# A transformer block on one core: where the last terms of the second MLP matmul are placed among the attention score tiles

**Profiler page.** One profiled execution on the slowest core, in us unless ns is written; L12 is line 12 of the kernel. 1 busy time (PEld: TensorE's weight loads), 2 busy tenths in 40 slices (PEclk: granted clock), 3 DMA queues, 4 the chain that ended last, 5 costly groups with the idle time before them and its releaser, 6 DMA issues.

```text
span 2121.5 us, 25778 instructions
## 1 busy us (share of the span) xinstructions
PE 2022.9 (95%) x9184; PEld 1323.7 (62%) x9184; DVE 1168.8 (55%) x1672; ACT 1506.8 (71%) x2222; POOL 481.1 (23%) x377
## 2 busy tenths in 40 slices
PE   7898988999999999999999999999999999998999
PEld 6544536476674747657575765747567574655887
DVE  5857738277382637658364474827628272555224
ACT  4888887778586777878768486878848577587322
POOL 2231110132212104063120302252221210232220
PEclk9999997899999999999999999999999999999999
DMA  5623200362302105053230303118030310404111
GB/s 175 182 73 80 60 29 1 71 172 78 94 12 67 58 21 151 22 136 133 75 91 22 104 21 87 65 68 222 22 99 9 77 46 21 134 24 102 60 40 59
DMA packets 65131, 162.53 MB, mean 77 GB/s; under 512 B 9429, under 2 KB 12005, under 8 KB 62215
## 3 DMA queue, kind: packets, MB, share of 16 engines
q1 hardware_dynamic: 65034, 161.26, 27.0%
HBM read 94.99 MB, written 14.70 MB: 52 GB/s over the span
## 4 chain that ended last, share of the span: by engine, by line
PE 73%; DVE 13%; ACT 8%; issue 4%; DMA 1%; SPq 1%; ACTq 0%; DVEq 0%
PE pair L1706 12%; PE tail L1605 12%; PE tail L1456 9%; DVE neg_max L1299 8%; PE pair L1413 8%; PE tail L1413 7%; PE pair L1690 6%; PE pair L1436 6%; PE pair L1456 4%; ACT pair L976 4%; PE pair L1481 3%; ACT probs L993 2%; PE tail L1436 2%; DVE attn_acc L1184 1%; PE pair L1397 1%
## 5 line engine op out<-in xcount | busy, mean ns | idle before, releaser
L1299 DVE TENSOR_REDUCE neg_max<-pair 128x1 f32<-128x1024 f32 x512 | 605.4, 1218 | 43.4 <-PE pair L1690 41.3
L976 ACT ACTIVATE pair<-pair,neg_max 128x1024 f32<-128x1024 f32 x512 | 557.4, 1089 | 91.9 <-DVE neg_max L1299 88.7
L993 ACT ACTIVATE probs<-pair 128x1024 f32<-128x1024 f32 x512 | 494.7, 1023 | 77.3 <-PE pair L1706 54.4
L1690 PE MATMUL pair<-k_st,q_st 97*128 97x512 f32 x896 | 292.8, 409 | 20.1 <-ACT pair L976 19.1
L1706 PE MATMUL pair<-q_st,k_st 99*128 99x512 f32 x896 | 277.6, 422 | 8.7 <-ACT pair L976 5.6
L1605 PE MATMUL tail<-probs,v_tok 128*32 128x512 f32 x2048 | 269.4, 604 | 5.0 <-ACT probs L993 5.0
L670 POOL TENSOR_TENSOR w_lo<-w_in,w_hi 128x512 fp32r<-128x512 f32 x128 | 162.4, 1288 | 480.3 <-ACT w_hi L884 287.4
L1706 PEld LDWEIGHTS pair<-q_st,k_st 99*128 99x128 f32 x896 | 149.9, 188 | 191.9 <-ACT probs L993 140.3
L1690 PEld LDWEIGHTS pair<-k_st,q_st 97*128 97x128 f32 x896 | 162.0, 190 | 94.1 <-ACT pair L976 56.0
L685 POOL TENSOR_TENSOR qkv_lo<-qkv_in,qkv_hi 128x512 fp32r<-128x512 f32 x48 | 61.5, 1300 | 679.3 <-DVE qkv_hi L1144 548.7
L1341 DVE TENSOR_TENSOR attn_ch<-tail,den_bc 128x512 f32<-128x512 f32 x32 | 22.1, 692 | 333.3 <-PE tail L1605 332.7
(11 more groups left out here) (158 smaller groups left out, 3305.9 us busy)
## 6 DMA issues: line engine op xcount, KB each, us to landing
w_in<-in_wfc SPq DMA_DIRECT2D x16, 1026.0 KB, 5.0
w_in<-in_wfc SPq DMA_DIRECT2D x64, 256.0 KB, 3.0
q_st<-q_hi SPq DMA_DIRECT2D x112, 128.0 KB, 2.4
k_st<-k_hi SPq DMA_DIRECT2D x112, 128.0 KB, 2.4
qkv_in<-in_wqkv SPq DMA_DIRECT2D x16, 769.5 KB, 4.5
attn_acc<-in_x SPq DMA_DIRECT2D x4, 2048.0 KB, 8.3
mlp_acc<-in_fc_b SPq DMA_DIRECT2D x4, 2048.0 KB, 15.9
q_st<-q_lo SPq DMA_DIRECT2D x56, 128.0 KB, 2.3
```

The source lines that it names most:

```text
L976: nc.scalar.activation(dst[:, :], dst[:, :], ACT.Exp, bias=neg_max[:, t:t + 1], accum_out=den[:, t:t + 1]).then_inc(exp_done, 1)
L993: nc.scalar.activation(probs[:, (kt % 2) * HG + h, :], place(units, "key", j)[:, :], ACT.Exp).then_inc(exp_done, 1)
L1299: nc.vector.tensor_reduce(neg_max[:, t:t + 1], place(units, "score", t)[:, :], AX_X, ALU.max, negate=True).then_inc(neg_max_ready, 1)
L1690: last = nc.tensor.matmul(dst[:, half * N:(half + 1) * N], stacks(n)[0][0:MAX_ROW, h, qt * P:(qt + 1) * P], stacks(n)[1][0:MAX_ROW, h, hal ...
```

**Old kernel.**

| what | value |
| --- | --- |
| time, median of 3 runs | 2124.78 us (2120.84 to 2125.66) |
| the profiled execution's own time | 2123.29 us |
| its span in the trace | 2121.5 us |
| PE busy | 2022.9 us (95%) |
| ACT busy | 1506.8 us (71%) |
| DVE busy | 1168.8 us (55%) |
| fc2 term matmuls beside the scores (`tail`, three terms) | 3 x 384, about 106 us busy each |
| chain that ended last | PE 73%, DVE 13%, ACT 8%, issue 4% |
| granted TensorE clock, mean | 0.988 |

**Task.**

```python
# B=4, N=1024 tokens, C=512, 16 heads of 32, MLP hidden 2048, all fp32
mod = silu(c) @ ada_w.T + ada_b
shift_msa, scale_msa, gate_msa, shift_mlp, scale_mlp, gate_mlp = split(mod, 6)
h = layernorm(x) * (1 + scale_msa) + shift_msa
q, k, v = heads(h @ qkv_w.T + qkv_b)
attn = softmax(where(mask, q @ k.T * HD ** -0.5, -1e9))
x = x + gate_msa * ((attn @ v) @ proj_w.T + proj_b)
h = layernorm(x) * (1 + scale_mlp) + shift_mlp
h = gelu(h @ fc1_w.T + fc1_b) @ fc2_w.T + fc2_b      # fc2: the second MLP matmul
x = x + gate_mlp * h
```

**Patch.** The four terms that stood behind key-major tiles 0 to 3 (the second and third term of the fc2 tiles 6 and 7) move forward to query-major scores 28 to 31. Behind score 28 now stands (6,1), behind 29 (6,2) and (7,0), behind 30 (7,1), behind 31 (7,2). DVE's addition of an fc2 tile follows from the same list: that of tile 6 now stands ahead of the row maximum of score 30, where it stood behind turn 1, and that of tile 7 directly behind turn 1, where it stood behind the reciprocals of the row sums. It holds in the 12 steps that carry the MLP.

```diff
@@ def fillers(n, with_mlp): @@
         values = [("v", half, k) for half in range(HALVES) for k in range(KT)]
         paired = [("fc2", tt, term) for terms in ((0, 1), (2,)) for tt in range(2) for term in terms]
         slots = list(enumerate(values + paired + [("fc2", tt, term) for tt in range(2, TT - 2) for term in range(3)]))
-        slots += [(27, ("fc2", TT - 2, 0)), (29, ("fc2", TT - 1, 0))]
-        slots += [(TILES + 2 * i + term - 1, ("fc2", TT - 2 + i, term)) for i in range(2) for term in (1, 2)]
+        slots += [(27, ("fc2", TT - 2, 0)), (28, ("fc2", TT - 2, 1)), (29, ("fc2", TT - 2, 2)), (29, ("fc2", TT - 1, 0))]
+        slots += [(29 + term, ("fc2", TT - 1, term)) for term in (1, 2)]
```

**After the run.** The edit cost 0.77% of the run time.

The changed kernel takes 2141.03 us (median of 4 runs, 2134.63 to 2144.83) against 2124.48 us: ratio 1.0077, 95% interval 1.0062 to 1.0092. It is slower, by more than forecast and just outside the range of 2128 to 2139 us. Its four executions differ in the granted clock of TensorE: the profiled one took 2134.63 us at a mean clock of 0.985, the others 2139.44, 2142.62 and 2144.83 us at 0.977, 0.977 and 0.974. The kernel before had 0.988 in its profile.

The account below looks back on a forecast made before the run. At scores 28 to 31 DVE and ACT, hardly waiting, set the pace until the moved terms delay them: 1.7 - 0.8 = 0.9 us per step, 12 times, about 11, taken as 10 us, gives 2134.5 us, range 2128 to 2139.

Parts of the forecast that it names:

- PE does not set the pace at query-major scores 28 to 31, and the moved terms will make it do so: Scores 28 to 31: DVE's maxima run back to back, 1.155 us each; four moved terms add 3.76 us of PE work.
- Exponential 31 slips by 1.7 us a step: End of the query-major scores: exponential 31 starts near 755.1 instead of 753.34, 1.7 us later.
- DVE's addition of fc2 tile 6 into the MLP sum is hidden: Ahead of the maximum of score 30: the 0.69 us addition fits on DVE while score 30 is awaited.
- 0.82 us a step, the two waits of 0.38 and 0.44 us, is all that can come back in the key-major stretch: Key-major stretch: ACT waits for score pairs held up by the terms; removing them returns at most 0.82 us per step.
- Behind exponential 31 ACT runs the key-major tiles without a gap, and the sum has only the delay of 1.7 and the gain of 0.8 us: Key-major stretch: no gap on ACT, turn 1 and its DMA add nothing; net 0.9 us per step.
- The way to the other side: Scores 28 to 31: rotating score tiles hide the terms, 0.82 us per step returns, 2115 us; faster by over 0.2%: 0.08.

**Why the prediction was wrong: the forecast held for the place and left out the clock.**

The change made the kernel slower by 0.77% (2124.5 to 2141.0 us, interval 0.62 to 0.92%). The forecast was slower, 2134.5 us, with a range to 2139.

**The main cause** has two halves of about the same size. About 8 us is the place: at query-major scores 28 to 31 DVE and ACT ran with hardly a wait, and the moved terms there let PE delay exponential 31 by more (20.1 us over the 12 steps) than the key-major stretch gives back (11.9 us). About 9 us is the clock: emptied of its terms, the start of the key-major stretch leaves PE short idle times, and behind them its granted clock falls to 1.2 GHz for 3.4 or 6.8 us. The same change with seven matmuls a step, whose results nothing reads, put into those idle times took 2131.8 us, ratio 1.0037 (1.0025 to 1.0049), where the change alone on the same chip took 2140.9 us, ratio 1.0080 (1.0061 to 1.0098): 8.4 us over the kernel before (2123.4 us) with the clock kept up, and 17.6 us without.

Point by point:

- **PE does not set the pace at query-major scores 28 to 31, and the moved terms will make it do so: right.** The scores there now start 1.39, 2.29 and 1.39 us apart, where the maxima had run at 1.155 us each, and DVE waits for PE ahead of the maxima of 29, 30 and 31 (0.16, 0.47 and 0.16 us in the step shown).
- **Exponential 31 slips by 1.7 us a step: right.** From exponential 28 to 31 a step takes 4.98 to 5.11 us instead of 3.39, 20.0 us over the 12 steps, 1.67 us each.
- **DVE's addition of fc2 tile 6 into the MLP sum is hidden: right.** Behind it DVE still waits 0.47 us for score 30.
- **0.82 us a step, the two waits of 0.38 and 0.44 us, is all that can come back in the key-major stretch: a little low at the full clock.** From exponential 31 to the first weighing a step takes 6.76 to 6.87 us instead of 7.8 where the clock stays up, so 1.0 us comes back, 11.9 us over the 12 steps of the run with PE kept busy. The waits were read as the idle time behind the end of an exponential of 1.03 us, but exponentials that wait for nothing start 0.90 to 0.94 us apart, so each wait had cost about 0.1 us more than it shows. The net cost of the place is then 20.1 - 11.9 = 8.2 us, not 10 or 11.
- **Behind exponential 31 ACT runs the key-major tiles without a gap, and the sum has only the delay of 1.7 and the gain of 0.8 us: this is the step that failed.** It holds where the clock stays up: the eight exponentials run in 7.45 us without a gap, and the last turn of the maxima, which the fourth head waits for, still comes in time. But PE's durations were taken from a stretch that the terms kept busy (7.63 of 7.81 us) and carried over to one where PE is busy for 4.95 of 6.76 us. A trace of the change at a mean clock of 0.977 shows the half level in 8 of the 12 steps, 37.5 us in all, and there 5.2 us more up to the first weighing and 2.9 us more from the first to the last weighing than the run with PE kept busy: 8.1 us. The sum of the prediction had no term for it: the clock's cost stood at nothing, and measured about 9 us (2140.9 against 2131.8 us).
- **The way to the other side, that the three rotating score tiles hide the terms and all of the waits come back, 2115 us: it did not happen.** Exponential 31 slipped by 1.6 to 1.7 us in every step. And the figure of 2115 us needs a condition that was not named, that the clock stays up. With 14 of the 16 matmuls of these terms left out of the kernel before, it took 2129.2 us (ratio 1.0020), at a mean clock of 0.964 to 0.970 and with 78.5 us at the half level behind the key-major starts. With eight otherwise useless matmuls a step put in their place it took 2115.5 us (ratio 0.9958). So the terms cost at least 8.4 us of stretch time where they stood before (the added matmuls still delay some tiles a little; 11.9 us by the run of the change with PE kept busy), and their other effect was to keep the clock up.

That the lower clock comes from PE's idle time, and not from the new order of the terms, is shown both ways: it came without any of the new order when the terms were left out, and it went in both kernels when matmuls were added that compute nothing that is used. The Trainium skill ("TensorE: Matmul & The Clock Gate", section "A second HAM failure mode: psum-queue depth-cycling") tells of a kernel in which PE idled briefly but often between groups of matmuls and its clock swung between the two levels; the trace here agrees, with idle times of 0.18 to 0.73 us ahead of a half-level stretch.

Moving only the two terms of fc2 tile 6 and leaving the two of tile 7 where they stood took 2151.2 us (ratio 1.0132), more than the whole change. It delays exponential 31 by 1.1 us a step, and nothing comes back for it even at the full clock (7.80 us from exponential 31 to the first weighing, as before): the two terms left in the key-major stretch hold up tiles 3 and 4 as they did, so the two that were moved had cost nothing in their old place. In seven of the 12 steps the terms left there now run at the half level behind the idle time of the moved ones: the waits that they cause grow from 0.38 and 0.44 us to 1.43 and 0.95. The forecast for that run (2129 us) failed in both parts. It had the place at 0.4 us a step, with half of the waits coming back; it is 1.1 us, 13.1 us over the 12 steps. And it took the half level to be rare and to cost nothing; the stretch from exponential 31 to the first weighing is 12.2 us longer than before over the 12 steps, all of it in the seven with a half level. A half-level stretch of 3.4 us costs most where PE is what the others wait for: 1.55 us here, 0.3 to 0.5 us in the whole change, where ACT is the one that is waited for.

Left open: why the executions of one and the same kernel differ (0.974 to 0.986 for the change, 2133 to 2145 us), that is, in which steps a given execution falls to the half level. In the one at 0.977 it was 8 steps, in the two at 0.985 and 0.986 the same three. Between 1.4 and 3.4 us by which the three traces of the change differ from that of the kernel before lie ahead of the first changed place, where the code is the same and the half-level stretches vary as well.

**What to carry to other kernels.**

Before filler work is moved to another stretch, ask in both places who sets the pace: a term costs nothing where PE would have waited anyhow (two of the four stood in such a place), and it delays the step where the others already run back to back (1.7 us for the three moved terms ahead of score 31). Then ask what the stretch that it leaves looks like from PE's side: if PE is left with many short idle times, its later matmuls may run at 1.2 GHz, and neither busy shares nor waits of the profile before show that. An experiment that leaves PE work out is not a measure of what the work costs until the idle time is filled again: here it read as 5.8 us slower (2129.2 against 2123.4 us), and with the clock kept up as at least 8.8 us faster (2115.5 against 2124.3 us).

**What the runs showed of the hardware.**

- Leaving out 14 matmuls a step made the kernel slower, and adding eight that compute nothing made it 13.7 us faster again (2129.2 and 2115.5 us; the kernel before took 2123.4 and 2124.3 us beside them). In the first, PE was busy for 2.43 of 3.60 us ahead of a fall to the half level.
- PE's idle times ahead of a fall need not be long: none was over 0.73 us in the eight steps that fell in the trace at a mean clock of 0.977.
- A half-level stretch of 3.4 us cost 0.3 to 0.5 us where ACT set the pace (the whole change) and 1.55 us where PE did (half of it).
- The mean granted clock of a profiled execution need not be that of the usual one. Two of three profiled executions of the change had 0.985 and 0.986 and lay 6 to 8 us under the medians, and the lower the clock of an execution, the longer in the main its time (2135.7 us at 0.980 and 0.983, 2143.3 and 2144.8 us at 0.974).
